# A new order of the query rounds, stores, output weights and last group, and the gate's residual add on GpSimd

**Trace summary.** One profiled execution on the slowest core, in us unless ns is written; L12 is line 12 of the kernel. 1 busy time (PEld: TensorE's weight loads), 2 busy tenths in 40 slices (PEclk: granted clock), 3 DMA queues, 4 the chain that ended last, 5 costly groups with the idle time before them and its releaser, 6 DMA issues.

```text
span 2425.7 us, 29447 instructions; the slowest of 8 cores (2407.7 to 2425.7 us)
## 1 busy us (share of the span) xinstructions
PE 2256.8 (93%) x10738; PEld 1033.7 (43%) x10880; DVE 1108.2 (46%) x1427; ACT 709.0 (29%) x691; POOL 452.7 (19%) x495
## 2 busy tenths in 40 slices
PE   4999988888899999999999669999999999999996
PEld 2555533333344444444444224444444444443442
DVE  3778755656565655455554216520033111243333
ACT  2333234446455555555555120000010000010110
POOL 0000000001343434343444200000012000022221
PEclk7999999999999999999999879999999999999998
DMA  8333312334988889888888772473347232456552
GB/s 200 128 134 125 85 48 70 96 91 103 208 188 214 183 218 192 211 194 209 196 208 206 139 195 98 137 255 125 134 163 219 92 151 70 171 172 222 178 178 77
DMA packets 168589, 381.03 MB, mean 157 GB/s; under 512 B 11136, under 2 KB 119680, under 8 KB 151680
## 3 DMA queue, kind: packets, MB, share of 16 engines
q1 hardware_dynamic: 130080, 247.48, 29.7%
q0 software_dynamic: 37648, 131.10, 28.3%
q10 hardware_dynamic: 720, 0.57, 0.1%
HBM read 339.26 MB, written 127.93 MB: 193 GB/s over the span
## 4 chain that ended last, share of the span: by engine, by line
PE 79%; DVE 8%; DMA 7%; issue 4%; ACT 1%; POOL 0%; SPq 0%; DVEq 0%; ACTq 0%; POOLq 0%
PE psB L414 14%; PE psA L475 9%; PE psA L414 9%; PE psC L414 9%; PE psB L475 9%; PE psC L475 8%; PE psM L475 5%; PE ps_k L328 4%; PE ps_v L338 4%; PE psN L475 4%; DMA y<-r 2%; DMA r<-aS 2%; DMA r<-wv_cm 1%; DVE r L651 1%; PE ps_tr L297 1%
## 5 line engine op out<-in xcount | busy, mean ns | idle before, releaser
L414 PE MATMUL psB<-r 128*128 128x512 bf16 x1883 | 446.6, 386 | 5.3 <-DVE r L618 2.5
L414 PE MATMUL psC<-r 128*128 128x512 bf16 x1253 | 291.7, 382 | 7.8 <-DVE r L626 6.2
L475 PE MATMUL psA<-r 128*128 128x512 fp8e4 (+1 forms) x1115 | 255.3, 382 | 44.0 <-DMA r<-aS 43.5
L414 PE MATMUL psA<-r 128*128 128x512 bf16 x1255 | 289.9, 379 | 2.2 <-DVE r L651 0.9
L414 PEld LDWEIGHTS psB<-r 128*128 128x128 bf16 x1920 | 189.9, 99 | 236.6 <-issue 19.2
L475 PE MATMUL psB<-r 128*128 128x512 fp8e4 (+1 forms) x1116 | 252.9, 379 | 0.2
L475 PE MATMUL psC<-r 128*128 128x512 fp8e4 (+1 forms) x1116 | 252.9, 379 | 0.2
L962 ACT ACTIVATE r<-r,os_bc 128x512 f32<-128x512 f32 x64 | 46.1, 722 | 599.3 <-DVE r L757 599.3
L414 PEld LDWEIGHTS psC<-r 128*128 128x128 bf16 x1280 | 126.1, 99 | 161.7 <-issue 14.2
L414 PEld LDWEIGHTS psA<-r 128*128 128x128 bf16 x1280 | 124.5, 98 | 148.3 <-issue 0.3
L475 PEld LDWEIGHTS psA<-r 128*128 128x128 bf16 x1120 | 110.4, 99 | 178.5 <-issue 48.8
(11 more groups left out here) (118 smaller groups left out, 2349.7 us busy)
## 6 DMA issues: line engine op xcount, KB each, us to landing
r<-hS SPq DMA_DIRECT2D x56, 1024.0 KB, 5.0
hS<-r SPq DMA_DIRECT2D x32, 1536.0 KB, 11.1
r<-dn_pre POOLq DMA_DIRECT2D x64, 512.0 KB, 7.9
r<-up_pre POOLq DMA_DIRECT2D x64, 512.0 KB, 8.4
wS<-r SPq DMA_DIRECT2D x32, 896.0 KB, 8.8
r<-wS SPq DMA_DIRECT2D x28, 1024.0 KB, 7.3
r<-x_own SPq DMA_DIRECT2D x16, 1024.0 KB, 6.0
r<-x_oth SPq DMA_DIRECT2D x16, 1024.0 KB, 4.9
```

What stands on the lines that cost most here:

```text
L414: mm = e.matmul(CHAIN[p][:, j * 512:(j + 1) * 512], w[:, c * 128:(c + 1) * 128], x[:, c * 1024 + j * 512:c * 1024 + (j + 1) * 512], start= ...
L475: mm = e.matmul(BK[b], hr[h % 4][:, c * 512 + tt * 128:c * 512 + (tt + 1) * 128], w[:, c * 1024 + piece * 512:c * 1024 + (piece + 1) * 512 ...
```

**Starting point.**

- time, median of 3 (lowest to highest): 2427.97 us (2425.31 to 2451.33)
- the profiled execution's own time, and its span: 2427.2 us, 2425.7 us
- TensorE busy: 2256.8 us, 93%
- VectorE, ScalarE, GpSimd busy: 1108.2, 709.0, 452.7 us
- TensorE busy, granted clock, from 447 to 550 us (query rounds): 86.82 of 103 us, 0.92
- DMA, granted clock, from 1400 to 1420 us: 223 GB/s, 0.50
- DMA, granted clock, from 1420 to 1440 us: 249 GB/s, 0.96

**Task.**

```python
xn = layernorm(x)                                  # x: 4 x 4096 x 2048
q, k, v = xn @ Wq.T + bq, xn @ Wk.T + bk, xn @ Wv.T + bv   # 16 query heads, 4 key heads of 128
sq, sk = elu(q) + 1, elu(k) + 1
kv = einsum('bhsd,bhse->bhde', sk, v)              # over the whole sequence
norm = einsum('bhsd,bhd->bhs', sq, sk.sum(axis=2))
attn = einsum('bhsd,bhde->bhse', sq, kv) / (norm[..., None] + 1e-6)
s = attn @ Wo.T
hidden = relu(einsum('bsd,hd->bsh', xn, sign(up_weight)) * up_scale)      # 8192 hidden
f = einsum('bsh,dh->bsd', hidden, sign(down_weight)) * down_scale * output_scale
y = x + s * silu(f)
```

**Modification.** Six things are moved. (1) The norm and value matmuls get other places, and VectorE and ScalarE do the query steps in another order. (2) The store of a round's results is cut in two, one for its four blocks and one for the four sums. (3) The first loads of the attention output are issued inside the last rounds, into other buffers. (4) The four blocks of the output weight are released one after another, and their sums are worked out later. (5) The last group of the down product finishes one bank after another. (6) The gate's last step, adding x, goes from VectorE to GpSimd, the store of the output from GpSimd's queue to ScalarE's, and the gate's buffers go from 4 to 8.

```diff
-NSLOT = {10: 0, 11: 1, 13: 2, 0: 3, 2: 4, 3: 5, 5: 6, 6: 7}
-MSLOT = {11: 0, 12: 1, 0: 2, 1: 3, 3: 4, 4: 5, 6: 6, 7: 7}
+NSLOT = {8: 0, 9: 1, 12: 2, 13: 3, 1: 4, 2: 5, 4: 6, 5: 7}
+MSLOT = {10: 0, 11: 1, 0: 2, 1: 3, 3: 4, 4: 5, 6: 6, 7: 7}
...
-        hst_rest = part(r1, 59, 12 * KB, BF16)
+        hst_blocks = part(r1, 59, 4 * KB, BF16)
+        hst_sums = part(r1, 63, 8 * KB, BF16)
...
-        hr = [part(r1, k, 8 * KB, BF16) for k in (0, 28, 42, 14)]
+        hr = [part(r1, k, 8 * KB, BF16) for k in (28, 0, 42, 14)]
...
# TensorE, the last group of the down product
+                    if stage == 1 and k == 13:
+                        for b in range(8):
+                            bank_free(stage, pi, tq, b)
+                            for kt in range(n_kt):
+                                if b == 0:
+                                    e.wait_ge(h_in[(h0 + kt) % 4], 16 * ((h0 + kt) // 4 + 1))
+                                w = second_operand(stage, pi, tq, kt)
+                                mm = bank_product(b, h0 + kt, w, kt == 0, kt == n_kt - 1)
+                            mm.then_inc(mm2_s, 1)
+                        continue
...
# VectorE, one round
                 if old is not None:
+                    sq(old, 2)
                     attn_mult(old, 2)
-                    sq(old, 2)
+                    sq(old, 3)
                     attn_mult(old, 3)
-                    sq(old, 3)
                 elif g > NQ:
-                    h_sums(g - 1)
+                    h_sums_first(g - 1)
+                    h_sums_second(g - 1)
                 u2(g)
...
                 if old is not None:
                     attn_mult(old, 4)
                     attn_mult(old, 5)
+                if g < NQ - 1:
+                    w_sums(g + 1)
+                if g < NQ:
+                    sq(g, 0)
+                if old is not None:
                     attn_mult(old, 6)
                 u3(g)
                 if old is not None:
                     attn_mult(old, 7)
-                    h_sums(old)
-                if g + 1 < NPAIR:
+                    h_sums_first(old)
+                if NQ < g < NPAIR - 1:
+                    w_sums(g + 1)
+                c22(g)
+                if old is not None:
+                    h_sums_second(old)
+                if NQ - 1 <= g <= NQ:
                     w_sums(g + 1)
                 if g < NQ:
-                    sq(g, 0)
-                    c22(g)
                     attn_mult(g, 0)
-                    c21(g)
+                    sq(g, 1)
+                c21(g)
+                if g < NQ:
                     attn_mult(g, 1)
-                    sq(g, 1)
-                    c12(g)
-                else:
-                    c22(g)
-                    c21(g)
-                    c12(g)
+                c12(g)
...
# VectorE, output weights
-                    if stage == 0 and p == "p2":
-                        for k in range(4):
-                            wo_sum(k)
...
                                 if p == "p2" and tq == 0 and b >= 4:
-                                    wo_sum(b)
-                                elif p == "p2" and tq == 1 and b >= 4:
+                                    wo_sum(b - 4)
+                                elif p == "p2" and tq == 1 and 2 <= b < 6:
+                                    wo_sum(b + 2)
+                                elif p == "p6" and tq == 0 and b >= 4:
                                     wo_sum(4 + b)
-                                elif p == "p6" and tq == 0 and b >= 4:
+                                elif p == "p6" and tq == 1 and b >= 4:
                                     wo_sum(8 + b)
...
# the gate: VectorE's part, then GpSimd's
             def finish(n):
-                k = n % 4
+                k, t = n % 4, t_g[n % 8]
                 e.wait_ge(silu_s, n + 1)
                 e.wait_ge(s_in[k], 16 * (n // 4 + 1))
-                e.tensor_tensor(t_g[k], t_g[k], s_ld[k], ALU.mult).then_inc(gs_s, 1)
-                e.wait_ge(gs_s, n + 1)
-                e.wait_ge(xr_in[k], 16 * (n // 4 + 1))
-                e.tensor_tensor(t_g[k], t_g[k], x_ld[k], ALU.add).then_inc(yadd_s, 1)
+                e.tensor_tensor(t, t, s_ld[k], ALU.mult).then_inc(gs_s, 1)
...
+            def residual(n):
+                k, t = n % 4, t_g[n % 8]
+                e.wait_ge(gs_s, n + 1)
+                e.wait_ge(xr_in[k], 16 * (n // 4 + 1))
+                e.tensor_tensor(t, t, x_ld[k], ALU.add).then_inc(yadd_s, 1)
...
# ScalarE, one round
                 if old is not None:
                     recip(old, 3)
+                    exp_q(old, 3)
                 copy_s1(g)
...
                 if g < NQ:
-                    exp_q(g, 1)
                     recip(g, 0)
                     recip(g, 1)
+                    exp_q(g, 1)
+                    recip(g, 2)
                     exp_q(g, 2)
-                    recip(g, 2)
-                    exp_q(g, 3)
...
# GpSimd's queue, output weights
             for i, blk in enumerate((0, 1, 2, 3)):
-                e.wait_ge(p_s[["p1", "p2", "p5", "p3"][i]], NPAIR)
+                if i == 0:
+                    e.wait_ge(p_s["p1"], NPAIR)
+                elif i == 1:
+                    e.wait_ge(p_s["p3"], NPAIR)
+                else:
+                    e.wait_ge(mm2_s, 8 * (i - 1))
...
# SyncE's queue
+            for g in range(NPAIR):
+                if J0 + 2 <= g <= J0 + NJ + 1:
+                    job_store(g - 2 - J0)
+                if g >= 1:
+                    blocks_store(g - 1)
+                    sums_store(g - 1)
+                if g == NPAIR - 1:
+                    h_load(0)
+                a11_store(g)
+                if g == NPAIR - 1:
+                    h_load(1)
+            blocks_store(NPAIR - 1)
+            sums_store(NPAIR - 1)
+            h_load(2)
+            h_load(3)
```

More of the change, by code:

```diff
@@ L165, in build @@
         s_ld = [part(r0, 56 + i, KB, BF16) for i in range(4)]
-        t_g = [part(r0, 80 + 2 * i, 2 * KB, F32) for i in range(4)]
+        t_g = ([part(r0, 80 + 2 * i, 2 * KB, F32) for i in range(4)] +
+               [part(r1, 81 + 2 * i, 2 * KB, F32) for i in range(4)])
         x_ld = [part(r0, 88 + 2 * i, 2 * KB, F32) for i in range(4)]
@@ L233, in build @@
         a11_out = [sem(f"a11_out{i}") for i in range(2)]
-        hst_out = sem("hst_out")
+        blk_out = sem("blk_out")
+        sum_out = sem("sum_out")
         j_in = sem("j_in")
@@ L258, in build @@
         yadd_s = sem("yadd_s")
-        y_out = [sem(f"y_out{i}") for i in range(4)]
+        y_out = [sem(f"y_out{i}") for i in range(8)]
         def xn_dst(st):
@@ L401, in attention_slots @@
                     if block in slots:
-                        of = g if block >= 10 else g - 1
+                        of = g if block >= 8 else g - 1
                         if 0 <= of < NQ:
@@ L450, in bank_free @@
                     e.wait_ge(t1_s, EMIT[name] * 16 + bt * 8 + b + 1)
-            for stage in range(2):
[L453 to L462, removed]
-                                    else:
[L464 to L485, removed]
@@ new lines, in second_operand @@
+            def second_operand(stage, pi, tq, kt):
+                p = PROD2[pi]
+                if stage == 0:
+                    if tq == 0:
+                        if p in ("p1", "p2", "p3"):
+                            e.wait_ge(wo_in[WOPOS[p]], 64)
+                        else:
+                            e.wait_ge(wot_s, dict(p5=4, p6=8, p7=12, p4=16)[p])
+                    return wo_b[WOPOS[p]]
+                i = pi * 4 + kt
+                if tq == 0:
+                    e.wait_ge(wd_in[i % 8], 16 * (i // 8 + 1))
+                return wd[i % 8]
@@ new lines, in bank_product @@
+            def bank_product(b, h, w, first, final):
+                tt, piece = b // 2, b % 2
+                for c in range(8):
+                    mm = e.matmul(
+                        BK[b],
+                        hr[h % 4][:, c * 512 + tt * 128:c * 512 + (tt + 1) * 128],
+                        w[:, c * 1024 + piece * 512:c * 1024 + (piece + 1) * 512],
+                        start=(first and c == 0), stop=(final and c == 7))
+                return mm
+            for stage in range(2):
+                n_kt = KT[stage]
+                for k in range(14):
+                    pi, tq = k // 2, k % 2
+                    h0 = k * n_kt + stage * NHO
+                    if stage == 1 and k == 13:
[8 more added lines that the diff above has]
+                        continue
+                    for kt in range(n_kt):
+                        h = h0 + kt
+                        e.wait_ge(h_in[h % 4], 16 * (h // 4 + 1))
+                        w = second_operand(stage, pi, tq, kt)
+                        for b in range(8):
+                            if kt == 0:
+                                bank_free(stage, pi, tq, b)
```

(85 more changed lines are left out.)

**Effect.** The edit saved 3.7% of the run time.

The changed kernel takes 2343.9 us (median of 4 runs, 2343.21 to 2345.31) against 2428.51 us before (here the median of 4): a ratio of 0.9633, with a 95% interval of 0.9574 to 0.9691, 84.6 us less.

A forecast was written before the change was run, and what follows sets the result against it. The prediction took TensorE, busy for 93% of the span, as the bound, so only its waits could pay. Gains of 35 + 25 + 9 + 5 = 74 us off 2428 gave 2354 us, 8 times in 10 between 2328 and 2385.

The forecast's parts named there:

- the term for the query rounds: Query rounds: of TensorE's 33.6 us wait for VectorE's query step, 25 us gained, part returning as shorter waits.
- The two small terms: The forecast's gains at the kernel's end, some 9 us, and from gate-stage waits for VectorE, about 5 us.
- The term for the hand-over: Start of the output product: 43.5 us wait for the first load, 8 to 10 us of stalls left, about 35 us gained.
- The term for the tail: After the last matmuls: eight banks queue for VectorE; with banks finishing one by one, some 9 us go.
- The term for the gate's waits: Gate stage: waits of 4.6 and 4.3 us for VectorE shrink when it gives up one operation, about 5 us.
- The rival: Product-bank drain 3 us later in eight rounds, first load still late, only the tail's 9 us won: 2443 us; no separate chance.

**Why the prediction was right.**

The prediction said 2354 us, with a range of 2328 to 2385; the kernel takes 2343.9. Direction and total were right, but the total came out partly by luck: the term for the query rounds was 16.6 us too small and that for the hand-over 18.2 us too large, and they cancelled. The two small terms were each some 4 us too small.

**Main cause.** The new order of the query rounds, in which the norm matmuls and VectorE's and ScalarE's steps are put in another sequence, brings half of the gain. With that order alone put back the kernel took 2383.91 us, 40.0 more, and only the query rounds changed: 296.2 us before, 254.6 after, 295.4 with the order put back (medians of the 8 cores).

**The term for the query rounds was 25 us; it is 41.6.** The prediction took 25 of the 33.6 us that TensorE waited for VectorE's query step (the operation that makes the operand of the norm matmul); the rest was to return as shorter waits. That part was right and the price was not complete. On core 0, from 330 us to the end of the query rounds, TensorE was idle for 270.0 - 232.2 = 37.8 us before and 226.0 - 211.85 = 14.15 after, 24 us less: of the old wait 1.2 us is left, and 9.8 us have returned as waits for the value matmul's bank. But each matmul also took 232.2 / 977 = 0.238 us before and 211.85 / 960 = 0.221 after. At the later pace the 977 would have taken 216 us, so 16 us more were lost to matmuls at the lower clock behind each wait. The mis-sized step is "I count 25 us": it priced the wait and left out the slow matmuls after it. Before, core 0, windows (us, busy us (matmuls), granted clock, DMA share, GB/s) and the timeline:

```profile
330.00:600.00 270.00, 232.20 (x977) 0.93 0.37 91
456.00:460.00 4.00, 4.00 (x20) 1.00 0.00 0
464.80:468.00 3.20, 3.20 (x9) 0.50 0.25 82
```

```profile
458.33 1.89 PE L414 MATMUL psB<-r 128*128 128x512 bf16 x8
464.40 0.58 PE L386 MATMUL psN<-r,ksbc 128*128 128x512 bf16 x1 [4.18 <-DVE r L651]
464.78 3.62 PE L414 MATMUL psB<-r 128*128 128x512 bf16 x8
```

After, core 0, the same window view:

```profile
330.00:556.00 226.00, 211.85 (x960) 0.99 0.53 110
```

Eight matmuls took 1.89 us ahead of the 4.18 us wait, at a granted clock of 1.00, and 3.62 us behind it, at 0.50. The Trainium skill, "TensorE: Matmul & The Clock Gate", Part 1, says that the clock is throttled by default and activity releases it, with two levels of 1.2 and 2.4 GHz; these rows agree, as the granted clock stands at 0.50 behind the wait and the matmuls there take about twice as long.

**One step alone gave nothing.** The prediction's reason was that one query step of VectorE stood behind sums (of the old results and of the next weights). Moving that step alone ahead of the sums in the kernel before gave nothing: the query rounds took 300.6 us instead of 296.2, the old wait fell to 2.8 us in all, and a new one of 38.9 us rose at the next norm matmul, since the sums now held up the join (VectorE's add that completes a block of the product), the join ScalarE's exponential, and that the reciprocal that frees the norm's bank. The change avoids this: it splits the sums, puts the weights' sums into an earlier gap and the reciprocals ahead of the exponential. Which of these pieces could be left out was not tried.

**The term for the hand-over was 35 us; it is 16.8, and the reason was only a small part of it.** "Some 35 us gained" assumed that the wait for the first load of the output product goes if that load is early and three of the four weight blocks are held back, at the price of 8 to 10 us of later stalls. The gap between the last round and the output product fell from 42.6 to 5.5 us, but the output product grew from 195.8 to 216.1. The mis-sized step is "8 to 10 us of stalls": they were 7.55, 11.84 and 6.1 us, 25.5 in all. The prediction's own 5.5 MB at 223 to 249 GB/s are 22 to 25 us of transfers, of which it let more than half hide under matmuls without saying why; the DMA engines are busy all through this stretch under either order (share 1.04 and 1.02). Core 0, before and after, windows as above:

```profile
1380.00:1400.00 20.00, 0.00 (x0) 0.50 1.04 179
```

```profile
1360.00:1380.00 20.00, 8.16 (x37) 0.79 1.02 226
```

Putting just these two measures back cost 4.5 us of time, 2.8 us in the two stages. The larger part comes from a piece that the prediction did not price: the store of a round's results cut in two. With the two measures put back and the store whole as well (and the gate, which acts later, partly as before), the gap was 41.2 us against 28.6 with the store cut, and a small store ahead of the first load took 8.75 us to issue instead of 0.36. A whole store with the two measures kept was not run, so they may stand in for part of it. In the hidden rounds the kernel with the whole store also lost 10.2 us, through one wait of 17.0 us of TensorE that goes back to the last query round's store; as these rounds took 771.0 us before, with the store whole too, the old query order did not have that loss.

**The term for the tail was 9 us; it is 12.9.** The tail is what follows the last matmul, and the prediction put its length down to eight banks queueing for VectorE. "Banks finishing one by one", in the last group of the down product, does shorten it, by 7.7 us, but it lengthens the down product by 4.8, since one bank then needs all four first operands at once. With the old last group the kernel takes 2345.91 us, 2.0 more. Nearly as much of the tail, 7.1 us, came from issuing the output's stores on ScalarE's queue: with them on GpSimd's queue, the banks finishing one by one and the add on VectorE, the tail was 14.3 us against 7.2. The prediction gave that move no price.

**The term for the gate's waits was 5 us; the stage shrank by 9.5, and not for the reason given.** The prediction said that the waits shrink "when it gives up one of its operations". Before, the down product took 788.0 us; in the changed kernel with the old last group it took 773.7 us on every core, without a single wait of TensorE, so the waits and the slow matmuls behind them were worth 14.3 us, and the stage's 9.5 us is that less the 4.8 us that the banks finishing one by one cost. With the add of x back on VectorE the stage took 780.6 us instead of 778.5, and only 0.3 of these 2.1 us is a wait for VectorE; with the stores back on GpSimd's queue too it took 781.0. That leaves, by exclusion, some 12 us for the gate's buffers going from 4 to 8; the 4 buffers were not put back alone. The trace of before agrees, as there VectorE waited for a buffer's store 12 times in the down product, and never after:

```profile
DVE r L749 <- DMA y<-r: 27.5, 12, 4.3
```

The rival, that the time would end at 2443 us because VectorE's new order delays the drain of the product banks by 3 us in each of eight rounds, did not come: in the query rounds of the changed kernel no product matmul waits for VectorE, and in the hidden rounds such waits are 9.6 us in all on core 0, where they were 7.7 before.

**What to carry to other kernels.**

Price a wait of TensorE with the slow matmuls behind it, and before moving the step it names, write down what the next engine in line will then wait for: one move only shifted this wait, a whole new order removed it. Undo a change part by part, as parts can stand in for each other: putting the last group or the add back cost some 2 us each, while a cut store and four more buffers, small pieces of the change, were worth some 12 us or more each, the buffers by exclusion. An operation given to GpSimd is not free for VectorE when both read two operands from SBUF.

**What the runs showed of the hardware.**

- VectorE's multiply of 128x512 f32 with both operands in SBUF takes 0.69 us alone and 1.6 to 1.82 us when it starts together with GpSimd's add; the add that reads a PSUM bank stays at 0.68. The Trainium skill, "SBUF — State Buffer", section "SBUF: two separate sides", says that an operation of VectorE with two SBUF inputs and one of GpSimd that reads SBUF lock each other out of a shared port pair; the trace agrees, and GpSimd's add itself took 1.27 us.
- When the last store is issued on GpSimd's queue, the span ended 9.2 us after the start of the issue (2367.63 to 2376.8) though that store landed in 2.5 us; on ScalarE's queue it ended 2.6 us after (2340.0 to 2342.6). In between, the trace holds one instruction of GpSimd, the DRAIN that closes its program: 8.96 us long there, 7.98 us in the kernel before, and 3.16 us in the changed kernel, whose last issue on that queue lies 20 us earlier. So 8 us of the tail of 21.3 us before lay behind the issue of the last store. What the DRAIN waits for the trace doesn't show.
- A queue whose stores meet a burst of loads can be held up in issuing: 256 KB took 8.91 us to issue behind a 1.5 MB store, and 0.36 us behind the same bytes in two pieces (0.5 and 1 MB), of which the first went out 4 us earlier.
